# A two-layer graph kernel: other neighbour pieces, a reordered last group and last normalization, and spread products in two instructions

### What is the reference?

```python
def layer(h, ...):                       # first layer, on 53125 edges sorted by dst
    c = w_comp[etype]
    msg = einsum('eb,ebo->eo', c, einsum('ei,bio->ebo', h[src], weight))
    a = tanh(relu(sum((h[src] @ A1.T + b1) * (h[dst] @ A2.T + b2 + rel_emb[etype]), -1) / sqrt(32)))
    nei = segment_sum(a[:, None] * msg, dst, 3125)
    curr = h[src[last_edge_of_each_node]] @ self_loop_weight
    return relu(where(in_degree > 0, nei + curr, 0))

x = layernorm(x + layer(x, ...))         # x is (3125, 32) float32
# second layer: the weighted Laplacian, summed by src
lap = segment_sum(edge_weight[:, None] * (x[dst] - x[src]), src, 3125)
x = layernorm(x + lap)                   # over the 32 features, eps 1e-5
```

### What does the change do?

It has four parts. The neighbour sums are taken in pieces of 6, 6, 6, 4 and 3 slots instead of five of 5, `curr` is added once for all of them ahead of the pieces, and the mean's factor is folded into the subtraction. Each spread product becomes two instructions, terms 0 and 1 in the first and term 2 in the second. In the last group, the remaining products of the group before stand ahead of the wait for the gather, and ScalarE does its four Abs before it copies the terms. In the last normalization, both banks are taken through each step together, and ScalarE makes the squares.

```diff
+    PIECES = [slice(a, b) for a, b in ((0, 6), (6, 12), (12, 18), (18, 22), (22, SLOTS))]
...
-            def slot1(t, b):
+            def slot1(t, b, last=False):
 
-                act.wait_ge(wx_ready, t + 1)
-                need(act, spread_ready1, (t - 1) * GC)
-                sc.activation(wx_terms[b][:, :, 0, :], wx[b][:, :, :], ACT.Copy).then_inc(term1_ready1, 1)
+                if not last:
+                    first_terms(t, b)
                 need(act, scattered1, (t - 1) * GC)
                 for j in range(GC):
-                    if j == GC - 1:
-                        act.wait_ge(rest_ready1, t + 1)
-                        sc.activation(wx_terms[b][:, :, 1, :], wx_rest[b][:, :, :], ACT.Copy).then_inc(term2_ready1, 1)
+                    if j == GC - 1 and not last:
+                        second_terms(t, b)
                     m = sc.activation(row_hot[b][:, j, :], iota_k[:, :], ACT.Abs, bias=neg_k[:, bass.ds(t * GC + j, 1)])
                 m.then_inc(dist_ready1, 1)
+                if last:
+                    first_terms(t, b)
+                    second_terms(t, b)
                 act.wait_ge(dist_ready1, t + 1)
                 sc.activation(row_hot[b][:, :, :], row_hot[b][:, :, :], ACT.Relu, bias=ones[:, 0:1], scale=-1.0
                               ).then_inc(hot_ready1, 1)
...
+            for n, ss in enumerate(BANKS):
+                act.wait_ge(cen_ready, n + 1)
+                sc.activation(sq[:, ss, :], cen[:, ss, :], ACT.Square).then_inc(sq_ready, 1)
...
+            for q in range(QS):
+                ve.wait_ge(curr_in[q], 16 * SQ)
+            link(v.tensor_tensor(h0[:, :, :], h0[:, :, :], curr[:, :, :], ALU.add))
+
+            def center(h, ss):
                 link(v.tensor_reduce(mean[:, ss], h[:, ss, :], AX, ALU.add))
-                link(v.tensor_scalar(mean[:, ss], mean[:, ss], 1.0 / D, None, ALU.mult))
-                link(v.tensor_tensor(cen[:, ss, :], h[:, ss, :], slots_b(mean[:, ss]), ALU.subtract))
...
+                return v.scalar_tensor_tensor(cen[:, ss, :], slots_b(mean[:, ss]), -1.0 / D, h[:, ss, :], ALU.mult, ALU.add)
...
-                ve.wait_ge(nei_in[q], 16 * SQ)
-                link(v.tensor_tensor(h1[:, ss, :], nei[:, ss, :], curr[:, ss, :], ALU.add))
-                link(v.tensor_tensor(h1[:, ss, :], h1[:, ss, :], h0[:, ss, :], ALU.add))
+            for q, ss in enumerate(PIECES):
+                ve.wait_ge(nei_in[q], 16 * (ss.stop - ss.start))
+                link(v.tensor_tensor(h1[:, ss, :], nei[:, ss, :], h0[:, ss, :], ALU.add))
...
-                v.tensor_tensor(spread[b][:, j, :, :].rearrange("p a (l f) -> p a l f", f=LW),
-                                slot_hot[b][:, j, :].rearrange("p (l f) -> p l f", f=LW).unsqueeze(1)
-                                .to_broadcast([P, TERMS, WIDE, LW]),
-                                wx_terms[b][:, j, :, :].unsqueeze(2).to_broadcast([P, TERMS, WIDE, LW]),
-                                ALU.mult).then_inc(spread_ready1, 1)
+                hot = slot_hot[b][:, j, :].rearrange("p (l f) -> p l f", f=LW).unsqueeze(1)
+                for terms in (slice(0, 2), slice(2, TERMS)):
+                    n = terms.stop - terms.start
+                    m = v.tensor_tensor(spread[b][:, j, terms, :].rearrange("p a (l f) -> p a l f", f=LW),
+                                        hot.to_broadcast([P, n, WIDE, LW]),
+                                        wx_terms[b][:, j, terms, :].unsqueeze(2).to_broadcast([P, n, WIDE, LW]), ALU.mult)
+                m.then_inc(spread_ready1, 1)
...
+            def slot1(t, b, half, new=True, old=True, last=False):
+
+                if last:
+                    for j in range(1, GC):
+                        spread_wx(t - 1, 1 - b, j)
...
+            with ve.Fori(1, GROUPS // 4 - 1) as i:
                 for u in range(4):
                     slot1(4 * i + u, u % 2, 2 * i + u // 2)
-            slot1(GROUPS, 0, GROUPS // 2, new=False)
+            for t in range(GROUPS - 4, GROUPS):
+                slot1(t, t % 2, t // 2, last=t == GROUPS - 1)
+            for j in range(1, GC):
+                spread_wx(GROUPS - 1, (GROUPS - 1) % 2, j)
...
+            for part, ss in zip(parts, BANKS):
+                m = v.tensor_scalar(mean[:, ss], part[:, :, D], -1.0, 1.0, ALU.mult, ALU.add)
             link(m)
-            link(v.tensor_tensor(h0[:, :, :], h0[:, :, :], h1[:, :, :], ALU.subtract))
+            for ss in BANKS:
+                m = v.tensor_tensor(h1[:, ss, :], x1[:, ss, 0:D], slots_b(mean[:, ss]), ALU.mult)
+            link(m)
+            for part, ss in zip(parts, BANKS):
+                m = v.tensor_tensor(h0[:, ss, :], part[:, :, 0:D], h1[:, ss, :], ALU.add)
+            link(m)
+            for ss in BANKS:
+                center(h0, ss).then_inc(cen_ready, 1)
             for n, ss in enumerate(BANKS):
-                layer_norm(h0, y_out, ss, QS + n + 1)
+                ve.wait_ge(sq_ready, n + 1)
+                v.tensor_reduce(var[:, ss], sq[:, ss, :], AX, ALU.add).then_inc(var_ready, 1)
+            for n, ss in enumerate(BANKS):
+                normalize(y_out, ss, len(PIECES) + n + 1)
```

More of the change, by code:

```diff
@@ L396, in graph_kernel @@
         curr_in = [sem(f"curr_in{i}") for i in range(QS)]
-        nei_in = [sem(f"nei_in{i}") for i in range(QS)]
+        nei_in = [sem(f"nei_in{i}") for i in range(len(PIECES))]
         cut_rows_in = sem("cut_rows_in")
@@ L415, in graph_kernel @@
         out_ready = sem("out_ready")
+        cen_ready = sem("cen_ready")
+        sq_ready = sem("sq_ready")
         out_stored = sem("out_stored")
@@ L590, in _ @@
                              ).then_inc(cut_rows_in, 16)
-            for q in range(QS):
-                ss = slice(q * SQ, (q + 1) * SQ)
+            for q, ss in enumerate(PIECES):
                 sp.wait_ge(x1_ready, q + 1)
@@ L599, in _ @@
                          (fill_zeroed, 8), (tab_stored, BPT + 3), (starts_stored, STREAMS - 1),
-                         (x1_stored, QS), (out_stored, 2)):
+                         (x1_stored, len(PIECES)), (out_stored, 2)):
                 sp.wait_ge(s, 16 * n)
@@ L688, in _ @@
                 po.wait_ge(sums_stored[b], 16 * (GROUPS // 2))
[L689 to L694, removed]
+            for q, ss in enumerate(PIECES):
+                for s in range(ss.start, ss.stop):
+                    g.indirect_dma_start(nei[:, s, :], None, scan_tab,
+                                         bass.IndirectOffsetOnAxis(end_u[:, s:s + 1], 0)).then_inc(nei_in[q], 16)
+            po.wait_ge(x1_stored, 16 * len(PIECES))
             def gather1(t, b):
@@ L1012, in norm_root, with first_terms @@
                 sc.activation(std[:, ss], var[:, ss], ACT.Sqrt, bias=eps_t[:, 0:1], scale=1.0 / D).then_inc(std_ready, 1)
-            for q in range(QS):
-                norm_root(q + 1, slice(q * SQ, (q + 1) * SQ))
+            for q, ss in enumerate(PIECES):
+                norm_root(q + 1, ss)
             act.wait_ge(neg_k_ready, 1)
-            def slot1(t, b):
+            def first_terms(t, b):
                 act.wait_ge(wx_ready, t + 1)
@@ L1022, in slot1, with second_terms @@
                 sc.activation(wx_terms[b][:, :, 0, :], wx[b][:, :, :], ACT.Copy).then_inc(term1_ready1, 1)
+            def second_terms(t, b):
+                act.wait_ge(rest_ready1, t + 1)
+                sc.activation(wx_terms[b][:, :, 1, :], wx_rest[b][:, :, :], ACT.Copy).then_inc(term2_ready1, 1)
+            def slot1(t, b, last=False):
+                if not last:
+                    first_terms(t, b)
                 need(act, scattered1, (t - 1) * GC)
                 for j in range(GC):
-                    if j == GC - 1:
-                        act.wait_ge(rest_ready1, t + 1)
-                        sc.activation(wx_terms[b][:, :, 1, :], wx_rest[b][:, :, :], ACT.Copy).then_inc(term2_ready1, 1)
+                    if j == GC - 1 and not last:
+                        second_terms(t, b)
                     m = sc.activation(row_hot[b][:, j, :], iota_k[:, :], ACT.Abs, bias=neg_k[:, bass.ds(t * GC + j, 1)])
                 m.then_inc(dist_ready1, 1)
+                if last:
+                    first_terms(t, b)
+                    second_terms(t, b)
                 act.wait_ge(dist_ready1, t + 1)
@@ L1035, in _ @@
                 slot1(t, t)
-            pairs(act, 2, GROUPS, slot1)
-            norm_root(QS + 1, BANKS[0])
-            norm_root(QS + 2, BANKS[1])
+            pairs(act, 2, GROUPS - 2, slot1)
+            slot1(GROUPS - 2, 0)
+            slot1(GROUPS - 1, 1, last=True)
+            for n, ss in enumerate(BANKS):
+                act.wait_ge(cen_ready, n + 1)
+                sc.activation(sq[:, ss, :], cen[:, ss, :], ACT.Square).then_inc(sq_ready, 1)
+            for n, ss in enumerate(BANKS):
+                norm_root(len(PIECES) + n + 1, ss)
         @block.vector
@@ L1378, in _, with normalize @@
```

(52 more changed lines are left out.)

### What did one profiled run look like?

How to read it: one execution, slowest core, us unless ns; L and a number is a source line. 1 busy time by engine, 2 the same in 40 slices (tenths; PEclk the granted TensorE clock), 3 DMA queues, 4 the chain that set the end, 5 groups by cost and what they waited for, 6 DMA issues and landing times.

```text
span 1346.4 us, 34376 instructions
## 1 busy us (share of the span) xinstructions
PE 1115.7 (83%) x11254; PEld 661.3 (49%) x11254; DVE 1058.5 (79%) x2841; ACT 847.4 (63%) x1444; POOL 914.7 (68%) x962
## 2 busy tenths in 40 slices
PE   4996089999999999999993049998999989998995
PEld 1443034455555555445551036665666666666663
DVE  8988636798888788868885458887888878887886
ACT  6873034465666566656661058887888878887883
POOL 3004776777777777777777767777777777777771
PEclk9997565999999999989996569999999999999998
DMA  6601366765666566556661111111111111111110
GB/s 209 143 0 33 69 118 136 154 117 107 112 111 111 107 112 112 109 103 110 111 111 28 24 14 14 13 14 12 14 14 14 12 14 14 13 14 13 14 14 15
DMA packets 215980, 86.82 MB, mean 64 GB/s; under 512 B 189404, under 2 KB 205031, under 8 KB 215876
## 3 DMA queue, kind: packets, MB, share of 16 engines
q0 software_dynamic: 36912, 45.90, 20.2%
q1 hardware_dynamic: 178626, 39.55, 14.4%
q10 hardware_dynamic: 398, 0.83, 0.2%
HBM read 67.07 MB, written 19.13 MB: 64 GB/s over the span
## 4 chain that ended last, share of the span: by engine, by line
POOL 38%; DVE 21%; PE 18%; issue 17%; DMA 3%; DVEq 1%; ACT 1%; SPq 1%; POOLq 0%; ACTq 0%
POOL gx L699 30%; DVE z L1273 6%; DVE arena L1195 3%; DVE arena L1196 3%; POOL gx L673 3%; PE ps L824 3%; PE ps L840 2%; PE ps L832 2%; DVE yT L1278 2%; PE ps L818 2%; POOL arena L685 2%; PE ps L846 2%; POOL arena L690 2%; PE ps L856 2%; DVE valT L1294 2%
## 5 line engine op out<-in xcount | busy, mean ns | idle before, releaser
L912 PE MATMUL ps<-arena 128*128 128x272 bf16 (+2 forms) x3744 | 500.1, 286 | 111.0 <-ACT arena L1031 94.1
L699 POOL DMA_INDIRECT gx<-x_tab,idx_dst x416 | 407.5, 980 | 139.8 <-issue 132.0
L673 POOL DMA_INDIRECT gx<-src_tab,sidx x416 | 395.1, 950 | 129.9 <-issue 123.4
L912 PEld LDWEIGHTS ps<-arena 128*128 128x128 bf16 x3744 | 340.3, 98 | 271.3 <-DVE arena L1409 132.4
L1409 DVE TENSOR_TENSOR arena<-arena 128x1020 bf16<-128x1020 bf16 x416 | 285.1, 686 | 21.7 <-DVE arena L1446 21.4
L1273 DVE TENSOR_TENSOR z<-ps,xsT 128x512 f32<-128x512 f32 x416 | 273.7, 679 | 24.5 <-PE ps L818 14.9
L1028 ACT ACTIVATE arena<-iota_k,arena 128x384 bf16<-128x384 f32 x416 | 230.0, 600 | 0.8 <-PE ps L912 0.8
L1031 ACT ACTIVATE arena<-arena,ones 128x1536 bf16<-128x1536 bf16 x104 | 163.8, 1575 | 3.4
L818 PE MATMUL ps<-compT,rep 48*128 48x512 bf16 x416 | 131.7, 398 | 0.0
L832 PE MATMUL ps<-z,base_w 128*32 128x128 f32 x3328 | 118.4, 285 | 0.5 <-ACT sum_rows L993 0.5
L978 ACT ACTIVATE compT<-ps 48x512 bf16<-48x512 f32 x104 | 61.4, 590 | 87.8 <-PE ps L863 87.8
(11 more groups left out here) (245 smaller groups left out, 1268.6 us busy)
## 6 DMA issues: line engine op xcount, KB each, us to landing
types_b<-type_tab SPq DMA_DIRECT2D x104, 86.0 KB
fill_tab<-arena SPq DMA_DIRECT2D x8, 832.0 KB, 8.8
gx<-src_tab,sidx POOLq DMA_INDIRECT x416
fill<-fill_tab SPq DMA_DIRECT2D x104, 64.0 KB
scan_tab<-sum_rows SPq DMA_DIRECT2D x104, 64.0 KB
gx<-x_tab,idx_dst POOLq DMA_INDIRECT x416
keep_all<-keep_tab SPq DMA_DIRECT2D x52, 64.0 KB, 5.6
src_tab<-x_sb SPq DMA_DIRECT2D x4, 400.0 KB
```

The costliest lines, as they stand in the source:

```text
L673: g.indirect_dma_start(gx[b][:, c % STREAMS, :], None, src_tab, bass.IndirectOffsetOnAxis(sidx[:, c:c + 1], 0)).then_inc(gathered[b], 16)
L699: g.indirect_dma_start(g1[b][:, c % GC, :], None, x1_tab, bass.IndirectOffsetOnAxis(idx_dst[:, c:c + 1], 0)).then_inc(gathered1[b], 16)
L912: m = te.matmul(sums[h], row_hot[b][:, j, h * P:(h + 1) * P], spread[b][:, j, a, 0:cols], start=False, stop=True, skip_group_check=True)
```

### How long did it take before?

| what | us |
|---|---|
| median of three runs | 1361.48 (1355.66 to 1365.64) |
| the profiled execution | 1348.18 |
| its span in the profile | 1346.4 |
| GpSimd busy | 914.7 (68%) |
| TensorE busy | 1115.7 (83%) |
| VectorE busy | 1058.5 (79%) |
| ScalarE busy | 847.4 (63%) |
| L1028, Abs of a chunk's row one-hots on ScalarE | 0.600 each, x416 |
| L1031, Relu of a group's row one-hots on ScalarE | 1.575 each, x104 |

### What happened to the run time?

Run time went up by 0.57%.

| | us |
|---|---|
| before, median of 20 runs | 1355.72 (1347.67 to 1367.77) |
| changed kernel, median of 20 runs | 1362.93 (1352.13 to 1371.79) |
| ratio | 1.0057, 95% interval 1.0034 to 1.0079 |
| profiled execution, before and changed | 1348.18 and 1368.15 |

A forecast was written before the change was run, and what follows sets the result against it. GpSimd's gathers were taken to pace the second scatter, so only its ends counted: split 0, last piece minus 1, last group about 1.5 sooner, normalization about 3 less. Minus 5.5 us took 1361.5 to 1356 us, range 1346 to 1366.

The forecast's parts named there:

- Work added to VectorE inside its wait for the gathers costs nothing: Second scatter: GpSimd sets the pace, VectorE waits 0.74 us a group, so work added inside that wait costs nothing.
- The term for the split: Second scatter: four more VectorE instructions a group, 0.25 to 0.65 us, fit under the 0.74 us wait; given 0 us.
- VectorE pays 0.25 to 0.65 us a group for the four instructions: Second scatter: a VectorE instruction's fixed part is some 0.16 us, more than half hidden back-to-back; 0.25 to 0.65 us a group.
- The last neighbour piece is 1 us shorter: Ahead of the scatter: one addition and the mean's scaling go (0.55 us), seven operations get shorter (0.5 us); minus 1 us.
- The last Relu starts 1.5 us sooner: Last group: row-number comparison leaves the path, previous products already done; Relu and last products come about 1.5 us sooner.
- The last normalization is about 3 us shorter: After the last product: subtraction, two scalings, squares and one root wait go or overlap; about 3 us off 10.9 us.
- The strongest way to slower is VectorE overrunning its wait: Second scatter: 0.25 us per extra instruction overruns the wait by 0.26 us in 104 groups, some 1383 us; over 1% slower: 0.06.

### Why was the prediction mostly right about the ends and wrong about the split?

**What decided the outcome.** The split of each spread product into two VectorE instructions lengthens the gathers on GpSimd, which pace the second scatter. Measured alone on the kernel before, the split makes it slower by 0.54% (1372.48 against 1362.53 us). Taken out of the changed kernel, it leaves a kernel that is 0.2% faster than before (1357.88 against 1360.71 us). In the traces the mean gather goes from 980 to 1005 ns, which over 416 gathers is the 10.5 us that their busy time grew (407.5 to 418.0 us): holds of up to 0.56 us grew from 7.0 to 19.8 us in sum, and those of about 1 us shrank from 9.5 to 7.2.

**How.** Slot one-hots (340 bf16 elements, one scalar a partition) come in pairs on VectorE. A gather that starts 0.03 to 0.18 us after the first of a pair started is in most cases held until about 0.18 us after that one-hot's start (131 of 142 in the changed kernel's trace). VectorE starts a group when its last gather lands, so its steps stand at nearly fixed distances from the gathers. The two split products ahead of the second pair of one-hots move that pair from 2.13 to 2.27 us after the start of the group, where the fourth gather of a group starts about 0.04 us later. In 63 of 104 groups it is then held for 0.1 us or more, mostly 0.14: gathers of 1.04 to 1.5 us went from 4 to 99, 68 of them on a one-hot and 28 on a pair of subtractions, which the split moved onto gathers as well. With only the two products ahead of the second pair of one-hots split there were 76, with only the two behind it 18, and with all split but one-hots a tenth as wide 5. The Trainium skill, page "SBUF — State Buffer", section "SBUF: two separate sides", states that VectorE and GpSimd share a pair of ports under an exclusive lock, and that the loser is blocked while an instruction in a two-port mode holds it. The traces agree in that a gather is held to a fixed moment after the one-hot's start, however late it came, and not slowed in proportion. They show no wait for the whole instruction: the hold ends 0.18 us after the start of a one-hot that is recorded with 0.30 us. No run here looks at the ports themselves, so the lock is the page's reason, and what the runs show is the hold.

**"Work added to VectorE inside its wait for the gathers costs nothing": wrong, and the step that failed.** The wait was read rightly. A group had 0.74 us of it before, 0.65 us were left after, and VectorE never became the limit. What failed is the conclusion that an engine with slack can't cost time: it slowed the engine that it was waiting for. The term for the split was put at 0 us and measured plus 11.1 us in the gathers' span. The sign was visible before: in its trace most gathers took 0.94 us, some that began on a pair of one-hots took 1.00 us, and 10 took 1.86 to 1.94 us:

```profile
1011.62 0.52 DVE L1418 TENSOR_SCALAR arena<-iota_lx,arena 128x340 bf16<-128x340 bf16 x2
1011.74 1.00 POOL L699 DMA_INDIRECT gx<-x_tab,idx_dst  x1 [0.30 <-issue]
...
1318.08 0.52 DVE L1418 TENSOR_SCALAR arena<-iota_lx,arena 128x340 bf16<-128x340 bf16 x2
...
1318.41 1.89 POOL L699 DMA_INDIRECT gx<-x_tab,idx_dst  x1 [0.30 <-issue]
```

**"VectorE pays 0.25 to 0.65 us a group for the four instructions": right in size, at the low end.** From its start to that of the next instruction a whole product took 0.60 us (1012.06 to 1012.66 in the trace before), a split one 0.67 us (1010.37 to 1011.04 in the changed kernel's), so 0.07 us each and 0.28 us a group.

**"The last neighbour piece is 1 us shorter": right.** From its first addition to the first gather 5.98 us became 4.79 us. The pieces part as a whole gained less in this pair of traces: from the first `curr` gather to the first gather of the scatter 72.65 us became 72.31 us, as one `nei` gather began on the new full-width addition of `curr` and took 1.72 us. The other traces have 72.3 and 73.1 us with the old pieces and 71.0 to 71.7 us with the new ones.

**"The last Relu starts 1.5 us sooner": right.** From the weighting of the last group to the Relu 3.10 us became 1.31 us, and the last products moved with it: from the Relu to the first read of the sums it was 6.3 us before and after.

**"The last normalization is about 3 us shorter": right for VectorE, too large for the kernel.** From the first read of the sums to the end of the last step 10.9 us became 7.5 us. But both banks now end together, and their stores are issued 0.8 us apart instead of 3.4; the execution ends 5.2 us behind the last step instead of 3.5. So 1.7 us were gained, not 3. The store behind the last step was left out of the sum.

**"The strongest way to slower is VectorE overrunning its wait": the wrong mechanism.** The kernel did become slower, but with VectorE still waiting. The forecast of 1356 us with 1346 to 1366 holds the measured 1362.93 us, and the change stayed within 1%; but a gain of 5.5 us was forecast, and a loss of 4.6 to 10.7 us was measured. That the range held the result is luck: the forecast started from 1361.5 us, the median of three runs, where 20 runs of the kernel before gave 1355.72, and this error of 5.8 us hid a part of the 12.7 us by which the sum was wrong (minus 5.5 against plus 7.2).

**What stays open.** Some gathers are held for about 1 us: 10 before, 7 after, 13 with the products whole, none with two small memsets added. With wide one-hots nearly all of them begin 0.06 to 0.15 us after the second one-hot of a pair started, about 0.1 us ahead of a product, and their hold reaches to the subtractions behind it. But of the gathers that begin there only some are held so long: 10 of 18 before, none of 12 with the memsets. Their number changes from trace to trace with hundredths of a microsecond, and there is one trace a kernel, so how much of each whole time is theirs is not settled. The stages from the last piece on sum to plus 5.5 us where the ratio gives 7.7 (0.0057 of 1355.72); no run here assigns the rest.

### What carries over to other kernels?

Where GpSimd issues the gathers that pace a stage, VectorE's instructions are not free, even while VectorE waits. Look at the spread of the single gathers, not at the mean alone: minimum 940 ns and some at 1080 or 1900 ns says that something holds them, and the timeline says what. Here the four added instructions cost VectorE 0.28 us a group in its own wait, and the 0.14 us by which they moved others cost the kernel 0.54%; so an instruction added ahead of such a meeting needs a run of its own. And a gain behind the last product is to be measured to the end of the last store, not to VectorE's last step.

### What did the runs show of the hardware?

- A gather of 128 rows on GpSimd took 0.94 us undisturbed. One that began 0.03 to 0.18 us after the first of two one-hots of 340 bf16 elements on VectorE was in most cases held up to 0.145 us (131 of 142 in the changed kernel's trace); 135 gathers that began in that time after a one-hot of 34 elements lost 0.7 us together.
- Some gathers that began about 0.1 us ahead of a product with two inputs on VectorE took 1.85 to 2.01 us, a hold that reaches through the product to the two subtractions behind it; others that began there took 0.94 to 1.05 us.
- Two stores of the result (234 and 156 KB) issued 3.4 us apart ended 3.5 us after VectorE's last step; issued 0.8 us apart they ended 5.2 us after it.
- Two memsets of one element a partition in each group, with all other work kept, made the kernel 0.38% faster (1355.57 against 1360.71 us) and took the gathers' span from 537.6 to 532.1 us.
- Dividing a product of 1020 bf16 elements into 680 and 340 cost VectorE about 0.07 us.
